# The branch to a TensorE loop by token count: compares gathered ahead of the 25 loops

## The edit

The tree of If and Else is replaced by basic blocks with labels. All compares of a choice stand together, ahead of the loops, each with a conditional branch to one of two labels; a side with one choice left is a single jump to that choice's loop. Then come the 25 loops, each followed by a jump to the common end. The loops themselves, their order of work and the other engines are the same; the two nops at either side of each If are gone. The loops stand in ascending order of their slots; before, the larger half of every pair stood first.

```diff
-                def by_tokens(choices, filled, par, e):
-
-                    if len(choices) == 1:
-                        expert(choices[0], par, e)
-                        return
+                def dispatch(choices, filled, name):
+
                     half = len(choices) // 2
-                    pe.nop()
-                    with pe.If(filled > choices[half - 1]):
-                        by_tokens(choices[half:], filled, par, e)
-                    with pe.Else():
-                        by_tokens(choices[:half], filled, par, e)
-                    pe.nop()
+                    sides = [(f"{name}_if_over_{choices[half - 1]}", choices[half:]),
+                             (f"{name}_if_up_to_{choices[half - 1]}", choices[:half])]
+                    pe.br_cond(filled > choices[half - 1], on_true=sides[0][0], on_false=sides[1][0])
+                    for label, side in sides:
+                        with nc.body(label, valid_engines=[pe.engine]):
+                            if len(side) > 1:
+                                dispatch(side, filled, name)
+                            else:
+                                pe.br(f"{name}_{side[0]}")
 
                 with pe.Fori(0, E // 2) as p:
                     for par in range(2):
@@ -1381,7 +1381,13 @@
                         filled = pe.value_load(n_kept[0:1, bass.ds(e, 1)], min_val=0, max_val=T)
 
                         wait_alone(pe, xT_split, e * XE + ST)
-                        by_tokens(list(range(BLOCKS[1][0] + LEAST, CAP + 1, STEP)), filled, par, e)
+                        choices = list(range(BLOCKS[1][0] + LEAST, CAP + 1, STEP))
+                        dispatch(choices, filled, f"width{par}")
+                        for slots in choices:
+                            with nc.body(f"width{par}_{slots}", valid_engines=[pe.engine]):
+                                expert(slots, par, e)
+                                pe.br(f"expert{par}_end")
+                        nc.switch_bb(f"expert{par}_end")
```

## What the kernel has to compute

```python
top_g, tok_idx = jax.lax.top_k(gates.T, cap)          # 8 experts, cap = 1280 slots, from 4096 tokens
xe = x[tok_idx]                                       # H = 512
h = jax.nn.silu(jnp.einsum('ech,ehi->eci', xe, gate_w)) * jnp.einsum('ech,ehi->eci', xe, up_w)   # I = 2048
ye = jnp.einsum('eci,eih->ech', h, down_w) * top_g[..., None]
out = jnp.zeros_like(x).at[tok_idx.reshape(-1)].add(ye.reshape(-1, H))
```

## The kernel as it stood

| what | value |
|---|---|
| time, median of 3 (lowest to highest) | 2732.74 us (2731.13 to 2733.76) |
| the profiled execution: its own time, its span | 2731.72 us, 2729.8 us |
| TensorE matmul busy | 2447.9 us (90%) |
| TensorE weight load busy | 2066.0 us (76%) |
| VectorE, ScalarE, GpSimd busy | 50%, 30%, 11% |
| chain that ended last: TensorE, "issue" | 83%, 7% |
| granted TensorE clock, mean | 0.946 |

### Profiler output for the unedited kernel

The page is one execution under the profiler, slowest core; times in us unless marked ns, Lnnn a source line. Parts: engine busy times, 40 slices in busy tenths (PEclk is TensorE's granted clock), DMA queues, the critical chain, the costliest instruction groups (busy, mean ns, idle before and its releaser), DMA issues.

```text
span 2729.8 us, 35958 instructions
## 1 busy us (share of the span) xinstructions
PE 2447.9 (90%) x12142; PEld 2066.0 (76%) x12143; DVE 1359.9 (50%) x2280; ACT 826.1 (30%) x1431; POOL 294.8 (11%) x382
## 2 busy tenths in 40 slices
PE   8955999979995999879997999967999799959996
PEld 6524888858884888768886888856888688848885
DVE  3644555535553555535553454433666455525554
ACT  3833222222222333312222222221333233322232
POOL 1212000030002000020002100021000300030002
PEclk9985999989997999989998999988999899979998
DMA  4532111141114111141113311122221411141112
GB/s 177 195 112 77 56 58 58 46 79 58 58 54 76 58 58 58 55 83 46 58 54 60 74 44 41 54 55 61 69 65 47 88 61 58 51 87 58 59 60 39
DMA packets 121784, 184.37 MB, mean 68 GB/s; under 512 B 7374, under 2 KB 73934, under 8 KB 121579
## 3 DMA queue, kind: packets, MB, share of 16 engines
q1 hardware_dynamic: 101643, 133.52, 15.2%
q0 software_dynamic: 20000, 48.77, 9.4%
HBM read 144.52 MB, written 40.37 MB: 68 GB/s over the span
## 4 chain that ended last, share of the span: by engine, by line
PE 83%; issue 7%; POOL 1%; DMA 0%; ACT 0%; DVE 0%; ACTq 0%; POOLq 0%
PE py L1286 9%; PE pg L1286 9%; PE py L1287 9%; PE py L1288 9%; PE pg L1288 9%; PE pg L1287 9%; PE pu L1286 9%; PE pu L1288 9%; PE pu L1287 9%; PE px L1279 2%; PE table_bank L157 1%; POOL out_dram L1113 0%; DMA y<-xn_rows,gather_row 0%; POOL y L198 0%; ACT y L1178 0%
## 5 line engine op out<-in xcount | busy, mean ns | idle before, releaser
L1286 PE MATMUL pg<-xT_hd,wg_hd 128*128 128x512 f32 (+7 forms) x1216 | 450.8, 371 | 198.9 <-issue 198.9
L1145 ACT ACTIVATE h_hd<-hfull 128x512 fp32r<-128x512 f32 (+1 forms) x384 | 215.8, 562 | 1106.5 <-DVE hfull L1199 1106.5
L1199 DVE TENSOR_TENSOR hfull<-silu,pu 128x512 f32<-128x512 f32 (+1 forms) x384 | 228.6, 595 | 644.6 <-PE pu L1288 644.6
L1254 DVE TENSOR_TENSOR y<-py,y 128x512 f32<-128x512 f32 x560 | 379.6, 690 | 327.3 <-PE py L1288 323.4
L1288 PE MATMUL pg<-xT_hd,wg_rs 128*128 128x512 f32 (+7 forms) x1216 | 440.5, 362 | 0.0
L1287 PE MATMUL pg<-xT_rs,wg_hd 128*128 128x512 f32 (+7 forms) x1216 | 440.0, 362 | 0.0
L1286 PE MATMUL pu<-xT_hd,wu_hd 128*128 128x512 f32 (+7 forms) x1216 | 434.9, 358 | 0.0
L1288 PE MATMUL pu<-xT_hd,wu_rs 128*128 128x512 f32 (+7 forms) x1216 | 434.7, 357 | 0.0
L1287 PE MATMUL pu<-xT_rs,wu_hd 128*128 128x512 f32 (+7 forms) x1216 | 434.7, 357 | 0.0
L1286 PE MATMUL py<-wd_hd,h_hd 128*128 128x512 f32 x1088 | 430.5, 396 | 0.0
L1287 PE MATMUL py<-wd_rs,h_hd 128*128 128x512 f32 x1088 | 423.8, 390 | 0.0
(11 more groups left out here) (218 smaller groups left out, 2237.9 us busy)
## 6 DMA issues: line engine op xcount, KB each, us to landing
w_raw<-in_L_ffn_gate_w_dram SPq DMA_DIRECT2D x65, 512.0 KB, 3.4
w_raw<-in_L_ffn_up_w_dram SPq DMA_DIRECT2D x65, 512.0 KB, 3.5
w_raw<-in_L_ffn_down_w_dram SPq DMA_DIRECT2D x65, 512.0 KB, 3.6
xg<-in_x_dram SPq DMA_DIRECT2D x8, 1024.0 KB, 10.1
out_dram<-x SPq DMA_DIRECT2D x8, 1024.0 KB, 5.1
xn_rows<-xn SPq DMA_DIRECT2D x8, 1024.0 KB, 4.4
out_dram<-in_x_dram SPq DMA_DIRECT2D x1, 2560.0 KB, 16.5
xrow<-xn_rows,gather_now POOLq DMA_INDIRECT x96, 3.8
```

The lines of the kernel that those rows point to most:

```text
L1145: nc.scalar.activation(h_hd[:, it, bass.ds(c0, width)], hfull[:, 0:width], ACT.Copy)\
L1199: nc.vector.tensor_tensor(hfull[:, 0:width], silu[:, 0:width], pu[q % 2][:, 0:width], ALU.mult).then_inc(hfull_done, 1)
L1254: nc.vector.tensor_tensor(y[:, t, :], py[t % 2][:, :], y[:, t, :], ALU.add)\
L1286: nc.tensor.matmul(dst, lhd, rhd, start=(n == 0), stop=False)
```

## Expected

TensorE was taken to set the end, its matmuls busy for 90% of the span. Removing 22 far jumps at 4.95 us saves 109 us; allowing 3 us and a few more given back, it predicted 2628 us, range 2605 to 2660 us.

## Measured

Change in run time: -4.1%.

The changed kernel takes 2618.99 us (2617.59 to 2620.69, 4 runs) against 2731.93 us, the median of 4 runs of the kernel before: ratio 0.9587, 95% interval 0.9571 to 0.9604. That is 113 us less, inside the range of the prediction.

A forecast was written before the change was run, and what follows sets the result against it.

The forecast's parts named there:

- the eight idle stretches before the experts: TensorE's idle time for instruction issue before each of the eight experts, 198.9 us in total, claimed to lie all on the chain.
- 40 far jumps before and 18 after: On TensorE's path through the experts: 40 before; after, one in per expert, one out for experts 1 to 7, three back.
- the 22 false compares: In the tree, each jumps over the upper half's loops; claimed to become short jumps within some hundred instructions.
- 4.95 us: Claimed idle time per far jump before the experts; 22 of them removed give 109 us.
- 90 us of them to stay: TensorE's idle time before the experts claimed to remain after the change, about 90 us.
- nearly free: Claimed cost of the false compares once they are short jumps within some hundred instructions ahead of the loops.
- the strongest way to the other side: Every taken jump costs its 5 us however short: 40 stay, 2733 us, or about 2745 us; no chance given.
- the next `y`: Its first write after an expert's last scatter: margin shrinks from 10.6 to about 2 us, perhaps waiting at expert 5; 3 us allowed.

## Looking back

### Why the prediction was right, and where it was off

**The main cause.** The change made the kernel 113 us faster (2731.93 to 2618.99 us) because TensorE waits for code 18 times instead of 40 before the experts. In the kernel before and the changed one a branch takes either 3.3 to 6.7 us or under 0.25 us; runs with added jumps, told below, point to the rule that a branch is long where its target is not among the code that the engine holds. The tree's compares stood between loops that are all different code: on the way in, a false compare went past the loops of the upper half, and on the way out each level that had been true added a jump. Idle time before the experts fell from 198.9 to 83.2 us, the long branches from 192.4 to 71.0 us, and 44 packets of instructions less were loaded, two for each of the 22 branches.

**Where TensorE was bounded there.** The prediction said that the eight idle stretches before the experts lie wholly on the path to the end. Right, but for 1.4 us of them ahead of expert 0, where the chain of waits runs over other engines (13.83 of 15.20 us): 115.7 us less idle time and 3.4 us of new waits make 112.3 us, and the profiled executions differ by 111.5 us. TensorE's matmul time did not move (2447.9 and 2447.7 us).

**The count of jumps.** It said 40 far jumps before and 18 after, from each expert's slots and the layout of the tree. Both counts are what the traces' long branches show. But the 22 that went are not the 22 false compares, as the prediction put it: of these ways in 8 stay, so 14 went, and with them 8 of the 15 jumps on the way out. The two numbers are equal by chance. Taking away the tree's nops alone, which lets each loop jump straight to the common end, left 32 and took 2683.57 us.

**The size of a jump.** This is the step that was mis-sized. The prediction gave every jump 4.95 us, about the mean of the idle time before, so 109 us for 22 of them and 90 us to stay. The jumps were not alike. In the kernel before, the first jump out of a loop took 3.3 to 3.8 us, a later one on the way out 5.0 us and a way in 5.1 us on average; at these prices the 22 that went come to about 111 us, near the 109 us given. The miss is in what stayed: 18 long branches of 3.9 us each. The seven first jumps out took 3.6 us as before, and the three jumps back 4.9 us (5.1 us before), but the eight ways in took 3.9 us, not 5.1. So 121.4 us of long branches went, 5.5 us for each of the 22, and the time came out 9 us below the 2628 us given. The short compares, taken as nearly free, gave 3.4 us back: short branches rose from 7.2 to 10.6 us in sum. Of the 118 us that this leaves, 115.7 us show as idle time; the rest went mainly before expert 4, whose 16.5 us of idle time hold only 12.2 us of long branches.

**Whether short jumps are nearly free.** They are, and this was the step on which the strongest way to the other side hung (no change, 2733 us, if every taken jump cost its 5 us). With one more short jump per expert in the changed kernel, to one of 25 small blocks right behind the compares, the kernel took 2620.78 us, and those jumps took at most 0.245 us.

But it is not the distance that decides, as the prediction's words "far" and "short" have it. With the same blocks moved behind the loops, right ahead of the common end, the jumps from a block to its loop took 3.7 to 5.1 us, yet the seven jumps out of a loop, no nearer than before, fell from 3.3 to 3.8 us to 0.17 to 0.3 us, and the kernel took 2618.0 us. With the blocks ahead of the last loop, near nothing else that runs, the jumps out took 3.5 to 4.9 us again and the kernel 2661.81 us. That fits a load that brings a block and the common end's code in together; what the engine holds was not seen directly. In this change the far targets were also those not held, so the wrong word cost the forecast nothing.

The Trainium skill says in "Runtime: NRT & Kernel Launch", section "Instruction fetch mechanics", that code is refilled in 16 KiB blocks, and that a taken branch to a target outside the present 2-page window has to fetch the target's page before it goes on. The first half agrees with the traces: 69 packets of 1.13 MB in all are 16 KB each. The second agrees in kind, with two packets and 3.3 to 6.7 us per such branch before and after the change, but not in the size of the window. With the blocks ahead of the common end, that end was reached in 0.17 to 0.3 us after a whole expert's loop. And the jump back in each loop, 0.08 to 0.23 us in the kernel before, reached over 288 matmuls and 288 weight loads in the narrowest case, which is over two blocks at the 256 instructions that the Trainium skill's section gives for a block. Here the measurement decides.

**What was given back.** The prediction allowed 3 us for the next `y`, which waits for the last scatter of the expert before, and put it at the narrow expert 5. Measured: 3.4 us of waits, 2.19 us of them at expert 5, the rest at experts 1 and 7 (0.18 and 1.02 us).

**What stays open.** Why a jump later in a series costs up to 3 us more than the first. The instruction packets in the traces show a part of it. Of the 40 long branches before, 14 have one packet that starts while they run, and take 3.9 us on average; 26 have two, and take 5.3 us. In the changed kernel 15 have one (3.7 us) and 3 have two (4.9 us), which goes with the cheaper ways in. Behind a loop, the first jump's second packet starts just after the jump is over, so a jump that follows at once meets it. The jump out before expert 2 in the changed kernel had one packet, of 1.0 us; the jump back right behind it had two side by side, of 1.7 and 2.2 us. Before expert 0 of the kernel before, where the DMA engines are 4% busy, the second and third jump, with two packets each, took 4.7 and 4.6 us after 3.7 us with one, so about 1 us comes without other traffic. The dearest, 6.66 us, lies before expert 5, where scatter and gather keep the DMA engines 61% busy; its two packets started only 2.6 us after the jump did. No run varied the packets or the traffic alone.

### What to carry to other kernels

Where one engine chooses at run time among many long bodies of code, count the jumps on the path taken that reach past a body, not the compares, and look at each branch's own duration in the trace: here it was up to 0.25 us, or 3.3 us and more. Put all the compares together ahead of the bodies, leave each body by one jump, and let no nop or empty block keep a chain of merging blocks alive (taking the nops away was worth 45 us here). A block that runs just before a body and stands beside the code that follows the body can bring that code in early; here that paid for the block's own jump and no more (2618.0 against 2618.99 us).

### What was not expected of the hardware

TensorE seems to keep code for longer than the last jump: with small blocks right ahead of the common end, loaded before an expert's loop, that end was reached in 0.17 to 0.3 us after the loop's four iterations. And a branch that waits for code can cost much more when it stands later in a series: 3.3 to 3.8 us for the first behind a loop and up to 6.66 us for a later one in the kernel before. The ways in that the change left took 3.9 us, where ways in had taken 5.1 us on average, so shortening a series made the jumps that stay cheaper as well.
